# Attention and mixture-of-experts layer on eight cores: a later turn for third tiles, fewer waits in front of loads, another order of the first loads and of the staging

**Profile.** How to read it: one execution, slowest core, us unless ns; L and a number is a source line. 1 busy time by engine, 2 the same in 40 slices (tenths; PEclk the granted TensorE clock), 3 DMA queues, 4 the chain that set the end, 5 groups by cost and what they waited for, 6 DMA issues and landing times.

```text
span 2504.9 us, 37693 instructions; the slowest of 8 cores (2438.5 to 2504.9 us)
## 1 busy us (share of the span) xinstructions
PE 2290.5 (91%) x13390; PEld 1144.5 (46%) x13390; DVE 851.3 (34%) x2114; ACT 736.0 (29%) x1410; POOL 531.7 (21%) x572
## 2 busy tenths in 40 slices
PE   4889999999999789999899989989979997999996
PEld 2445545545554434444444444444434443444443
DVE  3436667667678844374111011001101110111110
ACT  4544444444444411202222212211212121212221
POOL 0000000000000000111133342333423342334410
PEclk9999999999999889999999999999989998999998
DMA  8997888877789688849996999998899889979997
GB/s 202 196 134 104 114 124 107 117 122 108 110 126 138 151 178 172 182 81 157 223 200 124 205 181 215 187 204 205 153 205 208 191 150 206 206 166 161 216 206 173
DMA packets 97586, 413.74 MB, mean 165 GB/s; under 512 B 30464, under 2 KB 30720, under 8 KB 63616
## 3 DMA queue, kind: packets, MB, share of 16 engines
q0 software_dynamic: 91216, 373.56, 82.9%
q1 hardware_dynamic: 6192, 37.78, 4.9%
HBM read 824.48 MB, written 142.61 MB: 386 GB/s over the span
## 4 chain that ended last, share of the span: by engine, by line
PE 70%; DMA 19%; DVE 4%; issue 3%; ACT 1%; another core or an unknown queue 1%; POOL 1%; DVEq 0%; ACTq 0%; POOLq 0%; SPq 0%
PE psA L1063 23%; PE psD L1098 13%; PE psP L496 9%; PE psP L487 8%; DMA xg<-xln,tokx 5%; DMA ring<-wgu,iGU 5%; PE psW L352 4%; DMA wvb<-wv 4%; PE psP L478 3%; DMA wdr<-wdb,iD 3%; PE psPV L538 2%; PE psPT L527 2%; PE psS L513 2%; PE psT L1086 1%; DMA out<-yb 1%
## 5 line engine op out<-in xcount | busy, mean ns | idle before, releaser
L1063 PE MATMUL psA<-ring,XT 128*128 128x512 bf16 x3840 | 851.9, 382 | 9.6 <-DMA ring<-wgu,iGU 9.2
L1063 PEld LDWEIGHTS psA<-ring,XT 128*128 128x128 bf16 x3840 | 375.5, 98 | 457.0 <-issue 23.5
L1098 PE MATMUL psD<-wdr,hb 128*128 128x512 bf16 x1920 | 437.6, 388 | 41.2 <-ACT hb L1179 23.4
L1098 PEld LDWEIGHTS psD<-wdr,hb 128*128 128x128 bf16 x1920 | 188.2, 100 | 269.9 <-issue 64.2
L975 POOL DMA_INDIRECT ring<-wgu,iGU x206 | 205.4, 997 | 482.0 <-PE psA L1063 386.6
L1479 DVE COPY XT<-psT 128x1024 bf16<-128x1024 bf16 x104 | 67.6, 685 | 688.0 <-PE psT L1086 685.6
L496 PE MATMUL psP<-wvb,ln1T 128*128 128x512 bf16 x1024 | 243.5, 393 | 32.6 <-DMA wvb<-wv 32.6
L728 ACT ACTIVATE psb<-psS,st_at 128x512 bf16<-128x512 f32 (+1 forms) x320 | 205.2, 643 | 229.7 <-DVE st_at L593 225.3
L1473 DVE TENSOR_TENSOR hb<-psA,hb 128x512 bf16<-128x512 f32 x120 | 82.4, 690 | 486.0 <-PE psA L1063 467.9
L1173 ACT ACTIVATE hb<-psA,cst 128x512 bf16<-128x512 f32 x120 | 82.5, 687 | 537.4 <-PE psA L1063 530.2
L487 PE MATMUL psP<-ln1T,wkb 128*128 128x512 bf16 x1024 | 235.7, 384 | 0.0
(11 more groups left out here) (192 smaller groups left out, 1714.9 us busy)
## 6 DMA issues: line engine op xcount, KB each, us to landing
wdb<-wd POOLq DMA_DIRECT2D x64, 1024.0 KB, 23.8
xsl<-xkv SPq DMA_DIRECT2D x16, 1024.0 KB, 14.2
wvb<-wv POOLq DMA_DIRECT2D x4, 2048.0 KB, 21.7
wkb<-wk POOLq DMA_DIRECT2D x16, 512.0 KB, 7.6
wqb<-wq POOLq DMA_DIRECT2D x16, 512.0 KB, 16.9
x_res<-xkv SPq DMA_DIRECT2D x8, 1024.0 KB, 26.6
out<-x_res SPq DMA_DIRECT2D x8, 1024.0 KB, 8.3
ring<-sgu POOLq DMA_DIRECT2D x16, 512.0 KB
```

What stands on the lines that cost most here:

```text
L1063: mm = pe.matmul(psA[k % 4][:], XT[:, J % 8, ct, :], ring[q % NQ][:, ct, :], start=(ct == 0), stop=(ct == NCT - 1))
L1098: mm = pe.matmul(psD[d % 2][:], hb[J % 8][:, ic * 128:(ic + 1) * 128], wdr[co][:, ic, :], start=(ic == 0), stop=(ic == 7))
```

**Timings so far.**

| | before |
|---|---|
| time, median of 3 runs | 2512.15 us (2509.03 to 2548.41) |
| profiled execution: its time, span of the slowest core | 2506.5 us, 2504.9 us |
| spans of the eight cores | 2438.5 to 2504.9 us |
| PE busy | 2290.5 us, 91% of the span |
| DVE, ACT, POOL busy | 851.3, 736.0, 531.7 us |
| DMA queue of GpSimd (q0) | 82.9% of 16 engines' span |
| chain that ended last | PE 70%, DMA 19%, DVE 4%, issue 3% |

**Computes.**

```python
def _L0_attn_ref(x, Wq, bq, Wk, bk, Wv, bv, Wo, bo):      # x: (4, 2048, 2048), 16 heads of 128
    q = jnp.einsum('btc,hcd->bhtd', x, Wq) + bq[None, :, None, :]
    k = jnp.einsum('btc,hcd->bhtd', x, Wk) + bk[None, :, None, :]
    v = jnp.einsum('btc,hcd->bhtd', x, Wv) + bv[None, :, None, :]
    scores = jnp.einsum('bhtd,bhsd->bhts', q, k) * scale
    ...
    probs = jax.nn.softmax(scores + causal, axis=-1)
    y = jnp.einsum('bhts,bhsd->bhtd', probs, v)
    y = y.transpose(0, 2, 1, 3).reshape(Bn, Tn, H * D)
    return y @ Wo + bo

def _L0_ffn_ref(hidden_states, gate_w, expert_bias, w_gate, w_up, w_down, sw_gate, sw_up, sw_down):
    ...
    scores = jax.nn.sigmoid(logits)                        # 16 experts, the best 4 of each token
    _, topk_idx = lax.top_k(scores + expert_bias[None, :], TOP_K)
    ...
    def step(acc, ws):
        wg, wu, wd, cw = ws
        return (acc + cw[:, None] * _swiglu_ffn(x, wg, wu, wd), None)
    routed, _ = lax.scan(step, jnp.zeros_like(x), (w_gate, w_up, w_down, combine.T))
    shared = _swiglu_ffn(x, sw_gate, sw_up, sw_down)       # inner width 1024
    return (routed + shared).reshape(orig_shape)

x = x + _L0_attn_ref(_layernorm(x, axis=-1), ...)
x = x + _L0_ffn_ref(_layernorm(x, axis=-1), ...)
```

**Change tried.** It has five parts. The third tile of every unit is transposed behind the last quarter of the unit before, not behind its third quarter (and its gather's successor is issued there too). GpSimd's wait for the stores of the shared expert no longer stands in front of the first routed quarter loads of the loop, but in front of the first indirect store. The load of the first value weights is issued at once, not when the first row tile has landed; the third row tile waits for it, and the first key and query weights wait for the first value projection. Three staging blocks fewer go beside the first normalization (at tiles 8, 11 and 14, not at 3, 5, 7, 10, 12 and 14), and two fewer behind the output weights. The five go to the output projection, which then has two behind each of its four loads of shared weights and not 0, 1, 1, 1.

```diff
 def xpos(p, i):
-    return 3 if PN[p] == 1 and i == PN[p + 1] - 1 else i
+    return 3 if i == 2 or PN[p] == 1 and i == PN[p + 1] - 1 else i
...
-STAGED = {("ln", _i): 1 for _i in (3, 5, 7, 10, 12, 14)}
+STAGED = {("ln", _i): 1 for _i in (8, 11, 14)}
 for _h in range(13):
     STAGED[_h, 0] = 2
     STAGED[_h, 1] = 1 if _h % 4 == 3 else 2
 STAGED[13, 0] = STAGED[13, 1] = 1
-STAGED["wo", 0] = 4
+STAGED["wo", 0] = 2
...
         def attn_sp(sp):
             for i in range(16):
+                if i == 2:
+                    sp.wait_ge(s_wv, 16)
                 if i >= 3:
                     sp.wait_ge(s_lnb, i - 2)
                 sp.dma_start(out=xsl[i % 3][:],
...
-            pool.wait_ge(s_xkv[0], 16)
             load_v(0)
+            pool.wait_ge(s_proj, GN["v", 0, 0] + 1)
             load_k(0)
             load_q(0)
             pool.dma_start(out=mask_sb[:], in_=d_mask[:]).then_inc(s_mask, 16)
-            for i in (3, 5, 7, 9, 10, 12, 14):
+            for i in (8, 9, 11, 14):
                 pool.wait_ge(s_proj, GN["v", 0, i] + 1)
...
                 if 0 <= J - 5 < PN[0]:
                     gather(8 + J - 5 + 3)
-            for s in range(NY):
-                pool.wait_ge(s_sc[s], 32)
             for p in range(NU):
                 for qq in range(4):
                     load_quarter(4 + 4 * p + qq + NQ)
...
                     if i == 0:
-                        for t in range(T0[p - 1] if p else 7, J):
+                        for t in range(T0[p - 1] if p else 4, J):
                             pool.wait_ge(s_sc[t % NY], 16 * (t // NY + 1))
```

**Outcome.** Faster: a run takes 1.1% less time than it did.

| | before | after |
|---|---|---|
| time, median of 6 runs of each | 2530.28 us (lowest 2508.56) | 2483.8 us (lowest 2480.28) |
| ratio, after to before | | 0.9889, 95% interval 0.9873 to 0.9905 |
| the same pair on another chip | 2519.46 us | 2496.78 us, ratio 0.9913 (0.9895 to 0.9931) |

The change makes the kernel 1.1% faster, about 28 us of the 2512 us shown before; on another chip it was 22 us. The forecast was 2487 us. Its span is 2467.1 us, against 2504.9 us before. That is more than the kernel won: core 6 was the slowest core before, and the time always goes by whichever core is slowest.

The account below looks back on a forecast made before the run. The prediction took transfers to bound the start, and the DMA engines to be at 0.96 in the routed stage. Its terms, 15 + 3 - 2 + 9 = 25 us of 2512, gave about 2487 us, range 2464 to 2508.

Parts of the forecast that it names:

- The start: First projection and row tiles: value weights landing about 10 us sooner and three staging blocks fewer win 15 us.
- the row tiles would keep the lead: Before attention: three staging blocks fewer let row tiles keep the value weights' 10 us lead and shorten a later wait.
- Behind attention: Loads of residual rows and output weights: two staging blocks fewer cut TensorE's single 10.7 us wait by about 3 us.
- The moved blocks: Output projection: five added staging blocks mostly fit where DMA engines are nearly or partly idle, losing 2 us.
- The forecast's 50 us of transfers: Output projection: the five moved staging blocks need some 50 us of the DMA engines, by estimate.
- the strongest to the other side: Staging runs into routed loads, output buffer wait 25 us longer, unit hand-over 10 us more, start's gain lost: near 2540 us.
- The routed stage: Third tiles turned one quarter later shorten TensorE's 35.6 us of waits for gathered tokens, winning 9 us net.
- the step that most of what TensorE wins must be waited for later: Routed stage: with DMA engines at 0.96, most of up to 24 us won returns as waits before the ring.
- Its bound of 24 us: Routed stage: two or three products of 3.45 us in three gaps, up to some 24 us in all.
- The wait for the shared stores: Routed quarter loads: taking this wait away starts them sooner while TensorE has enough buffered, winning nothing.

**Why the prediction was right in its sum and off in most of its terms.**

The forecast was 2487 us, made of 15 us at the start, 3 us behind attention, 2 us lost to the moved staging blocks, 9 us in the routed stage and nothing for the wait taken away. The kernel took 2483.8 us. The main cause of the gain is that five staging blocks (copies from memory to memory, float32 read and bfloat16 written, 1 MB each as written) were moved out of two stretches in which they shared the DMA engines with loads that TensorE waited for: on the slower core of each pair the shared expert began at 1008.1 us instead of 1033.1, 25 us of the 28, of which 1 to 3 us belong to the start's order. With these blocks moved one group at a time, the two groups gave 7 us (the three beside the first normalization, ratio 0.9973) and 11 us (the two behind the output weights, ratio 0.9956), and with the start's order as well 19 us (0.9923).

- **The start: size about right, cause partly wrong.** The forecast gave the first place to the value weights that land sooner. They did land 13 to 14 us sooner (first projection at 24.4 us instead of 38.1). But with that part alone the first product of attention weights and values began at 169.3 us, no sooner than before (168.7) and 1 us sooner than other kernels with the old start on the same chip: the lead ran into row tiles that arrived 15 to 18 us after they were waited for, because six staging blocks still shared the engines. With three blocks fewer and the old order it began at 159.8 us; with both, at 156.8 to 159.0 us in three kernels, and at 154.5 us in the result's own trace. So the blocks are worth about 9 to 11 us, and the order 1 to 3 us more once they are gone: 12 to 14 us, against 15 forecast. The step that failed is that the row tiles would keep the lead.
- **Behind attention: right mechanism, mis-sized, 3 us forecast against 9 to 11.** The forecast let two of four blocks take away a third of a 10.7 us wait for the residual rows. The wait all but vanished (3.0 us with these two blocks moved alone, 1.7 us in the whole change), and the time from the first product of attention weights and values to the shared expert fell by 9 us, from 864.4 to 855.5. The row to size it by was the wait itself: it existed only on the later core of each pair (10.7 to 11.5 us there, none on the others), the loads of that core landed up to 53.5 us after issue, and two blocks fewer brought them to 45.3 us, enough to cover nearly all of it. The Trainium skill's "DMA: Bandwidth & Descriptors", section "Queues, rings and completion order", says that a DMA engine serves the queues that have work for it in turn, a packet at a time. By that rule staging on GpSimd's queue slows residual rows on SyncE's, and the trace agrees in direction: 53.5 us with four blocks, 45.3 with two.
- **The moved blocks: forecast 2 us lost, 3 to 5 measured.** The idle stretch that was counted on (a DMA share of 0.16 for 30 us) was filled, as forecast, but not only filled: the engines then stayed full to 1200 us, and from the shared expert's first product to the first routed transposition the later cores took 185.0 us with all of the moves, against 180.3 with none (181.8 and 179.2 in the traces of the result). TensorE waited 1.6 to 9.1 us longer for the output buffer that the first stores hold, on three cores. The forecast's 50 us of transfers for the five blocks named no row; from 1010 to 1200 us the DMA engines of core 5 were busy some 43 us longer with all of the moves. This was the way named as the strongest to the other side, at a small part of its feared size.
- **The routed stage: forecast 9 us, measured 3 to 5 where it was run apart.** Turning the third tile one quarter later took away the wait for gathered tokens as forecast (35.6 to 6.4 us), and much of it came back elsewhere. Without the turn, one core waited 33.0 us for tokens, 9.4 for ring buffers and 1.3 for down weights, 43.7 in all; with it 8.0, 24.2 and 11.4, 43.6 in all. On another core the sum fell from 56.0 to 40.7 us, so the step that most of what TensorE wins must be waited for later held on some cores and not on all; and the wait came back in front of the down weights as much as in front of the ring (on core 6, 4.7 to 19.9 us and 9.2 to 14.5). The DMA engines were at 0.93 to 0.97 in this stage either way. The turn alone gave a ratio of 0.9979 (0.9959 to 0.9999), about 5 us, an interval that does not exclude 9. Taking it out of the whole change cost 4.6 us, of which 2.7 us fall into the routed stage. On the result's own chip two later cores won 10 and 8 us there, so the term can have been near its 9 us on that chip; no part was run alone beside it. Its bound of 24 us was also low by its own terms, as two or three products of 3.45 us at each of three gaps make 21 to 31 us.
  Where the few us come from is open. One candidate is the clock: behind the 15 us wait the granted clock was 0.71 for 7 us, the first transposition took 1.86 us where one without a wait took 0.89, and the 32 products behind it 7.74 us instead of 6.92, an estimated 5 us for three such waits. The Trainium skill's "TensorE: Matmul & The Clock Gate", "Part 1", puts the engine at half rate, 1.2 GHz, when it has been idle. By that rule the transposition behind the wait takes twice as long, and the trace agrees, 1.86 us against 0.89. But this is not what the turn gave back: over the routed stage TensorE was busy 1193.7 us without the turn and 1198.1 with it on one core, and 1188.7 before and 1188.5 after on another chip. What did fall is TensorE's waits for ScalarE and VectorE (the hidden rows and the transposed tokens), from 42.7 to 38.0 us on the first of these cores and from 40.4 to 27.4 us on the second; no run isolated them.
- **The wait for the shared stores: forecast nothing, no effect seen.** The whole change without the turn (0.9929) and the same kernel with that wait still in place (0.9923) differ by less than their intervals, on two chips, so an effect of some us would be hidden.

The sum came out because errors met. In the traces of the result the later cores won 14.2 us at the start (15 forecast) and 10.8 behind attention (3 forecast), and lost 2.6 in the shared expert (2 forecast). Of the 28 us some 5.5 are then left for the routed stage by subtraction (9 forecast). On the chip where the parts were run alone, the start and behind attention gave 23 us, 4.7 were lost before the routed tiles and the turn gave some 5, in all 23.5 us, and the whole change measured 22.7 us on the second chip. That the total fell within 4 us of the forecast is in part luck: the 8 us too few behind attention were met by some 3 to 4 too many in the routed stage and 1 too many at the start.

**What to carry to other kernels.**

Before moving a load forward, ask what the loads behind it will wait for: an earlier first load won 13 us at its own wait and 1 us at most at the first attention product, until the background copies beside the row tiles were thinned out. Background copies belong where the DMA share is low, and no more of them than the idle time there holds; they are best taken from stretches where TensorE names a transfer as its releaser. In this routed stage, with the DMA engines busy 0.93 to 0.97, moving the consumer of one transfer for the most part moved the wait, on some cores wholly and on one by less than half, so add up all waits for transfers before and after, not the one that was attacked, and on more than one core.

**What the runs showed of the hardware that was not expected.**

- Neighbouring cores do not run evenly. In all nine profiled executions one core of each pair reached the shared expert 21 to 38 us after the other (before: 999.8 to 1001.1 us against 1031.5 to 1035.0 us), and which one it was changed from run to run (before 0, 2, 5 and 6, with the turn alone 1, 2, 5 and 6). Why they part is not shown. The Trainium skill's "HBM Reference", section "Specifications (TRN2)", has the two cores of a memory domain share 716 GB/s, some 358 GB/s for each. The traces show the pair as the unit in which the cores part, but the slowest core of before read and wrote 386 GB/s over its span, above that share, and the measurement decides.
- A kernel whose time is that of the later cores gains from relief that the earlier ones don't need: two staging blocks fewer behind the output weights brought the later cores to the shared expert 7 to 10 us sooner (1026.2 us, against 1033.1 before and 1034.2 and 1036.2 for two kernels with four blocks on the same chip) and the earlier ones not at all (999.0 to 1004.7 us).
